# Ternary layer: the first bias moves from VectorE into TensorE's accumulation, and Gelu reads PSUM

**Trace summary.** How to read it: one execution, slowest core, us unless ns; L and a number is a source line. 1 busy time by engine, 2 the same in 40 slices (tenths; PEclk the granted TensorE clock), 3 DMA queues, 4 the chain that set the end, 5 groups by cost and what they waited for, 6 DMA issues and landing times.

```text
span 4171.8 us, 55363 instructions
## 1 busy us (share of the span) xinstructions
PE 3502.1 (84%) x21646; PEld 1908.1 (46%) x21646; DVE 2172.7 (52%) x5054; ACT 1534.8 (37%) x2362; POOL 272.7 (7%) x227
## 2 busy tenths in 40 slices
PE   7888788887787499997888888898977979878889
PEld 5333333433433388885444344453344533444534
DVE  7664664663673466665634435534437244463343
ACT  5343343343334234443533224423334332253322
POOL 0000010000001244441000000000000000000000
PEclk9899899899889699999999999998999989999999
DMA  7302301400410587774012211113021031201130
GB/s 284 96 9 85 92 10 47 130 10 7 159 20 19 127 241 218 222 224 108 17 20 32 59 27 37 27 26 64 1 52 37 1 40 51 52 11 26 27 65 11
DMA packets 208088, 291.06 MB, mean 70 GB/s; under 512 B 101020, under 2 KB 165166, under 8 KB 191088
## 3 DMA queue, kind: packets, MB, share of 16 engines
q1 hardware_dynamic: 190805, 266.95, 24.1%
q0 software_dynamic: 17024, 20.53, 2.4%
HBM read 208.74 MB, written 77.23 MB: 69 GB/s over the span
## 4 chain that ended last, share of the span: by engine, by line
PE 53%; DVE 24%; DMA 8%; ACT 8%; issue 4%; SPq 2%; POOL 1%; another core or an unknown queue 1%; DVEq 0%; ACTq 0%; POOLq 0%
PE ps L859 5%; DVE max_parts L2027 5%; PE ps L1366 5%; PE ps L809 5%; PE ps L811 4%; PE ps L810 4%; PE ps L997 3%; PE ps L1212 3%; PE ps L1219 3%; PE ps L957 3%; PE ps L980 2%; DVE minus_max_context L2163 2%; ACT arena L1545 2%; DMA x_tokens<-scr_x_normalised,arena 2%; PE ps L1140 2%
## 5 line engine op out<-in xcount | busy, mean ns | idle before, releaser
L859 PE MATMUL ps<-ternary_W,ident 128*128 128x512 f16 x2420 | 738.0, 415 | 136.4 <-ACT arena L1606 38.5
L2027 DVE TENSOR_REDUCE max_parts<-ps 128x1 f32<-128x512 f32 (+3 forms) x768 | 384.4, 552 | 197.4 <-PE ps L960 123.6
L1477 ACT ACTIVATE arena<-ps 128x256 f32<-128x256 f32 (+7 forms) x512 | 319.0, 650 | 446.9 <-PE ps L980 242.3
L859 PEld LDWEIGHTS ps<-ternary_W,ident 128*128 128x128 f16 x2420 | 238.5, 104 | 476.9 <-issue 150.1
L1545 ACT ACTIVATE arena<-ps 77x1024 f32<-77x1024 f32 x192 | 190.6, 1017 | 285.7 <-PE ps L1132 280.9
L1947 DVE CAST arena<-arena 128x256 f16<-128x256 f32 (+3 forms) x424 | 160.1, 378 | 235.6 <-ACT arena L1643 133.3
L2440 DVE TENSOR_REDUCE max_parts<-ps 128x1 f32<-128x512 f32 x256 | 169.9, 689 | 169.2 <-PE ps L1339 166.8
L1949 DVE TENSOR_TENSOR arena<-arena 128x256 f16<-128x256 f32 (+3 forms) x424 | 245.9, 580 | 14.7
L1707 ACT ACTIVATE arena<-ps 128x1024 f32<-128x1024 f32 x128 | 130.6, 1024 | 330.3 <-PE ps L1355 330.3
L957 PE MATMUL ps<-k_stack,q_stack 96*128 96x512 f16 (+3 forms) x576 | 195.4, 376 | 66.2 <-DVE max_parts L2027 36.0
L1366 PE MATMUL ps<-arena 128*96 128x512 f32 x512 | 246.1, 592 | 1.7 <-ACT arena L1707 1.7
(11 more groups left out here) (439 smaller groups left out, 7215.6 us busy)
## 6 DMA issues: line engine op xcount, KB each, us to landing
arena<-scr_expert_weights SPq DMA_DIRECT2D x52, 1024.0 KB
k_stack<-scr_expert_weights SPq DMA_DIRECT2D x26, 1024.0 KB
q_stack<-in_exp_W SPq DMA_DIRECT2D x16, 1024.0 KB
scr_expert_weights<-k_stack SPq DMA_DIRECT2D x16, 1024.0 KB, 4.9
q_stack<-scr_q SPq DMA_DIRECT2D x108, 128.0 KB, 4.1
scr_q<-arena SPq DMA_DIRECT2D x48, 256.0 KB, 3.7
k_stack<-scr_q SPq DMA_DIRECT2D x72, 128.0 KB, 4.2
scr_q<-arena SPq DMA_DIRECT2D x16, 512.0 KB, 4.2
```

What stands on the lines that cost most here:

```text
L859: pe.matmul(s[:, 0:CH], ident[:], Wq1[:, 0, 0:CH], start=True, stop=True)
L1477: act.activation(PR[:, n % NP, kt * P:T], slot(L, "ST", g, kt, j)[:, kt * P:T], ACT.Exp).then_inc(*did("act", L, "exp", g, kt, j))
L2027: dve.tensor_reduce(mpart[:, j * NT + t, c:c + 1], slot(L, "S", g, t, j, c)[:, 0:n], AX, ALU.max).then_inc(*frees("dve", L, "S", g, t, j, c))
```

**Starting point.**

| what | us |
|---|---|
| time before, median of 3 | 4179.78 (4163.04 to 4184.63) |
| the profiled execution's own time | 4174.28 |
| its span in the profile | 4171.8 |
| TensorE matmuls busy (share of the span) | 3502.1 (84%) |
| VectorE busy | 2172.7 (52%) |
| ScalarE busy | 1534.8 (37%) |
| mean granted clock of TensorE | 0.931 of full speed |
| one sequence's ternary layer: first H1 matmul starts, last H2 matmul ends | 2024.37, 2069.03 |

**Reference program.**

```python
def bitlinear(x, W, b):
    w_scale = jnp.clip(jnp.mean(jnp.abs(W)), EPS, None)
    Wq = _ste(W, jnp.clip(jnp.round(W / w_scale), -1.0, 1.0) * w_scale)
    x_scale = jnp.clip(jnp.max(jnp.abs(x), axis=-1, keepdims=True), EPS, None)
    xq = _ste(x, jnp.clip(jnp.round(x * (QB / x_scale)), -QB - 1.0, QB) * (x_scale / QB))
    return jnp.einsum('bnd,hd->bnh', xq, Wq) + b
h = bitlinear(x, W1, b1)            # 256 -> 1024
h = jax.nn.gelu(h, approximate=False)
return bitlinear(h, W2, b2)         # 1024 -> 256
```

**Patch.** H1 of a tile starts with two matmuls of 32-bit values, a diagonal matrix of the tokens' inverse scales against the broadcast bias, and the ternary matmuls accumulate on top. Gelu then reads PSUM with the token's scale. ScalarE makes the diagonals, four for each chunk, VectorE takes the inverse of the scales once for each chunk. VectorE's dequantisation and the filler matmul of H1 are dropped. In the list QZ 0, H1 2 and QZ 1 come 0.8 us earlier.

```diff
-        for kind, t, at in (("H1", 0, 0.0), ("H1", 1, 1.4), ("QZ", 0, 2.8), ("H1", 2, 5.0), ("QZ", 1, 6.4), ("HR", 0, 6.4), ("HQ", 0, 7.4), ("H1", 3, 8.6),
+        for kind, t, at in (("H1", 0, 0.0), ("H1", 1, 1.4), ("QZ", 0, 2.0), ("H1", 2, 4.2), ("QZ", 1, 5.6), ("HR", 0, 6.4), ("HQ", 0, 7.4), ("H1", 3, 8.6),
...
+        diagonal = [area(32 * c + 28, TCH * P).rearrange("p (t c) -> p t c", c=P) for c in range(2)]
...
                     s = claim("A", "L1", "H1", c, t)
-                    busy(s, 1)
+                    pe.wait_ge(*of("act", "L1", "diagonal", c, t))
+                    for h in range(2):
+                        pe.matmul(s[:, h * CH:(h + 1) * CH], diagonal[c][:, t], b1b[:, h * CH:(h + 1) * CH], start=True, stop=False)
                     pe.wait_ge(*of("act", "L1", "xqT", c))
                     for h in range(2):
                         for k in range(KD):
                             mm = pe.matmul(s[:, h * CH:(h + 1) * CH], xqT[c][:, k, t * P:(t + 1) * P], Wq1[:, k, h * CH:(h + 1) * CH],
-                                           start=k == 0, stop=k == KD - 1)
+                                           start=False, stop=k == KD - 1)
...
+                    act.wait_ge(*of("act", "L1", "xq", c, 2))
+                    act.wait_ge(*of("dve", "L1", "xinv", c))
+                    for t in range(TCH):
+                        n = 64 + TCH * c + t
+                        act.activation(diagonal[c][:, t], identf[:], ACT.Copy, scale=sm[:, n:n + 1]).then_inc(*did("act", "L1", "diagonal", c, t))
...
-                    act.wait_ge(*of("dve", "L1", "h", c, t))
-                    act.activation(hb[c][:, t % 2], hb[c][:, t % 2], ACT.Gelu).then_inc(*did("act", "L1", "gelu", c, t))
+                    act.wait_ge(*of("pe", "L1", "H1", c, t))
+                    if t >= 2:
+                        act.wait_ge(*of("dve", "L1", "hr1", c, t - 2))
+                    n = 24 + TCH * c + t
+                    act.activation(hb[c][:, t % 2], slot("L1", "H1", c, t), ACT.Gelu, scale=sm[:, n:n + 1]).then_inc(*did("act", "L1", "gelu", c, t))
+                    released(("L1", "H1", c, t), "act", ("L1", "gelu", c, t))
...
+                dve.reciprocal(sm[:, 64:72][:, a], sm[:, 24:32][:, a]).then_inc(*step("L1", "xinv", c))
...
-                elif kind == "H1":
-                    t, = i
-                    dve.wait_ge(*of("pe", "L1", "H1", c, t))
-                    if t >= 2:
-                        dve.wait_ge(*of("dve", "L1", "hr1", c, t - 2))
-                    n = 24 + TCH * c + t
-                    dve.scalar_tensor_tensor(hb[c][:, t % 2], slot("L1", "H1", c, t), sm[:, n:n + 1], b1b, ALU.mult, ALU.add).then_inc(*step("L1", "h", c, t))
-                    released(("L1", "H1", c, t), "dve", ("L1", "h", c, t))
```

**After the run.** Run time went up by 1.2%.

The changed kernel takes 4225.69 us (median of 4 runs, 4213.0 to 4238.65) against 4180.25 us. The ratio of the runs is 1.0125, with a 95% interval of 1.0104 to 1.0147: the change makes the kernel slower by about 50 us.

A forecast was written before the change was run, and what follows sets the result against it. VectorE was taken to bound the ternary stage before, TensorE after: 40 to 42 us of work plus 2 to 3 idle, put at 42 to 44 against 44.7, about 11 us won over four sequences, so 4169 us, between 4138 and 4194.

The forecast's parts named there:

- VectorE limits the stage, one sequence's ternary layer, before, and the change takes 10.2 us from it: Ternary layer of one sequence: VectorE busy 39.40 of 42.00 us; dropping 32 dequantisations of 1.277 us leaves it about 29 us.
- The limit moves to TensorE, with 40 to 42 us of work: Ternary stage, 8 tiles: TensorE's other work of 3.3 us a tile plus the diagonal's matmuls gives 5.0 to 5.2 us each.
- the price: TensorE, each tile: two added 32-bit matmuls of 512 columns, 1.9 us from existing ones, taken as 1.7 to 1.9 us.
- 2 to 3 us of TensorE idle on top, so 42 to 44 us for the stage: End of the stage: the last tile's rounding, conversion, transposes, copy and H2 overlap with nothing, some 2 to 3 us idle.
- 1 to 4 us won in a sequence, about 11 us in all: Ternary stage in each of four sequences: 42 to 44 us instead of 44.7, claimed as 1 to 4 us won each.
- Gelu's release of the slots and the fixed order could make TensorE wait 3 us a sequence more, 4192 us: Strongest opposing case: Gelu frees two PSUM slots in fixed order, TensorE waits 3 us more a sequence on top of 42.
- If VectorE stayed the limit nearly 40 us would be won: Ternary stages: with VectorE still the limit, its saved 10.2 us a sequence would give nearly 40 us; not expected to hold.
- ScalarE's diagonals and VectorE's inverse cost about nothing: Ternary stage: ScalarE's eight small diagonals and VectorE's inverse for each chunk run while TensorE waits, costing about nothing.
- The earlier Gelu helps the first tile, where VectorE is starved: First tile of the stage: the earlier Gelu helps only there, where VectorE is starved for TensorE; no size given.
- The kept fillers delay real work: TensorE in the ternary stage: kept fillers, which stood in idle time before, now delay real work; no separate size given.

**Why the prediction was wrong.**

The prediction was 4169 us, a small gain, with a range up to 4194; the kernel takes 4225.69 us, 1.25% more than before.

**The main cause** of the measured loss is that two costs of about the same size came together, the order of the work and TensorE's added work, against a saving on VectorE that is worth 0.38% when neither stands in its way. The order is the one that the prediction missed. Each ratio below is good to about 0.2 points, a point being 1% of the time before.

The order cost 0.77 points of the 1.25: with Gelu moved ahead in ScalarE's list and the three list times put back, the ratio to the kernel before fell from 1.0125 to 1.0048, and with the bias matmuls left out (the first bias is then not added) the same two repairs took it from 1.0035 to 0.9962. PSUM slots used to be freed by VectorE's dequantisation and are now freed by Gelu, at Gelu's place in ScalarE's fixed list; and the 0.8 us shift of three list entries put one more tile's H1 ahead of the first H2 on TensorE. The engines then wait for each other in a circle: in the first sequence TensorE stands for 3.12 and 4.95 us until a Gelu ends, VectorE for 13.85 us until the first H2 ends, and behind the gaps TensorE's granted clock is 0.86 instead of 1.00. The list times alone brought the ratio to 1.0042, moving Gelu alone to 1.0055.

The work cost as much: leaving the two 32-bit matmuls of each tile out took the ratio from 1.0125 to 1.0035 with the orders as built, and from 1.0048 to 0.9962 with both repaired, 0.90 and 0.86 points. This work the prediction had in its sum.

Point by point:

- *VectorE limits the stage, one sequence's ternary layer, before, and the change takes 10.2 us from it.* Right: VectorE was busy 39.4 of 44.7 us, and 29.9 us after the change, 9.5 us less.
- *The limit moves to TensorE, with 40 to 42 us of work.* Right once the orders were repaired: 42.2 us busy. Right too was the price, 1.7 to 1.9 us a tile; it is 1.71 us where matmuls follow each other without a gap. As the kernel was built it was 46.2 us, about 4 us more, because after the gaps the matmuls ran at the lower clock.
- *2 to 3 us of TensorE idle on top, so 42 to 44 us for the stage.* This term failed: it was too small. With both orders repaired the idle time was 6.7 us (48.8 less 42.2). Behind the last tile it was 3.3 us (1.19 for a conversion and 2.12 for the last copy), not far from the 2 to 3 us; but TensorE waits for conversions also between tiles, another 3.3 us (1.38 us twice, 0.29 and 0.22), which the prediction put at nothing. With 2.5 us in place of the 6.7 the stage would have been 44.7 us, as long as before; as it was, the kernel with both orders repaired lost 20 us (ratio 1.0048) and at 4197.52 us stood 4 us above the range. In the changed kernel the idle time was 12.1 us (58.3 less 46.2).
- *1 to 4 us won in a sequence, about 11 us in all.* This does not follow from the terms. 42 to 44 us against 44.7 is 0.7 to 2.7 us a sequence, 3 to 11 us in all, and 40 to 42 us with 2 to 3 on top is 42 to 45.
- *Gelu's release of the slots and the fixed order could make TensorE wait 3 us a sequence more, 4192 us*, named as the strongest way to the other side. This step failed by its size, and it is most of the distance from the range, from 4197.52 to 4225.69 us. The mechanism was right: against the kernel with both orders repaired the four stages together are 42.0 us longer (237.0 against 195.0), 10.5 us each. In the first sequence it is 9.5 us (58.3 against 48.8), 5.5 us of it idle and 4.0 us longer matmuls at the lower clock. Four times 3 us on top of 4169 would also have been 4181 us and not 4192.
- *The shift of the list* did not appear in the prediction at all. Putting it back gave 0.83 of the 1.25 points; its entry for H1 of the third tile alone 0.61 of them (with only that one put back the ratio was 1.0064). Writing out the merged order of both chunks before and after would have shown that one H1 overtakes the first H2.
- *If VectorE stayed the limit nearly 40 us would be won.* Its condition never held: with the matmuls left out and both orders repaired, VectorE was busy 29.9 of 38.8 us and the kernel won 0.38%, 16 us. TensorE (29.5 us) and ScalarE (29.6) are then as busy as VectorE, and none is busy throughout.
- *ScalarE's diagonals and VectorE's inverse cost about nothing.* Consistent with the trace, where the first diagonal matmul follows the transposes before it without a gap, but no run tested them by themselves.
- *The earlier Gelu helps the first tile, where VectorE is starved.* It did not: in the first sequence VectorE's first QZ began 4.4 us after the stage's first matmul, before (2024.37 to 2028.80) as after (2016.11 to 2020.50); in the second it took 3.5 us before and 4.4 after.
- *The kept fillers delay real work.* Not tested. They are about 8.6 of TensorE's 42.2 us.

The rule that TensorE's matmuls stay in program order and only weight loads are pulled ahead, and that ScalarE and VectorE work strictly first in, first out, stands in the Trainium skill, "TensorE: Matmul & The Clock Gate", in the step on LDWEIGHTS of its Part 2 and in "Architectural detail". The trace agrees: the Gelu of a tile whose input was complete at about 2026.6 us started at about 2032.5, behind a copy that was not ready until 2030.6 and another tile's Gelu.

**What to carry to other kernels.**

When the operation that frees a buffer moves to another engine, the buffer's producer inherits that engine's place in its queue: look up what stands ahead of the new reader in its list, and what that waits for. Write out the merged order of every engine before and after even a small change of nominal times; here putting one overtaking step back gave 0.61 of the 1.25 points. When a load is moved to an engine with slack, compare its new busy time plus the waits that nothing covers, those between tiles too, with the stage's length, 42.2 and 6.7 us against 44.7 here, and not the busy time alone.

**What the runs showed of the hardware.**

A 32-bit matmul of 128x512 occupies TensorE four times as long as a 16-bit one: packed, four records (two matmuls) take 1.71 us, 0.86 us each, and four 16-bit matmuls of the same size take 0.86 us, 0.22 us each. The Trainium skill, "Perfetto Trace Analysis", gives in a footnote to its table of engine peaks half the rate for one kind of 32-bit matmul (FP32_LOW_HIGH). The trace shows half for each of the two records that a matmul leaves, and a quarter for the matmul.

Idle gaps can cost TensorE twice. In the changed kernel, after gaps of 3.12 and 4.95 us, the same pair of matmuls took 2.42 and 3.57 us instead of 1.71, and the mean granted clock of the stage was 0.89, against 0.98 with both orders repaired. But a gap does not always bring the lower clock. With only the list entry of the third tile's H1 put back, the same wait of 3.12 us was followed by a mean clock of 0.67 (over 5.2 us) in the first sequence and of 1.00 in the third, where the pair took 1.82 us and the whole stage 49.5 us instead of 53.6. In the kernel before, a wait of 2.43 us was followed by a clock of 0.61 (over 3.4 us) in the first sequence, and one of 2.46 us by 1.00 in the second. What decides between the two is not shown here.

What the lower clock costs depends on who sets the pace: about 4 us of a stage where TensorE does (53.6 against 49.5), at most 2 us where VectorE did (44.7 against 42.7 in the kernel before).

Gelu reading PSUM and applying the token's scale takes 1108 ns on average for 128x1024, against 1050 ns from the on-chip memory without a scale before: the move cost ScalarE 58 ns a tile.
